# A two-layer attention tower: last scores in other banks a slot sooner, masked keys ahead of norms, late q and k ahead of v, another order of pixel loads

### What does this kernel compute?

```python
h = _L0_tok_ref(x, L0_tok_W)                      # (64, 49, 768) @ (768, 192)
h = _layernorm(h + _L0_attn_ref(h, ...))          # 12 heads of 16, causal, q @ rel added to the scores
h = _layernorm(h + _L0_ffn_ref(h, ...))           # routed qkv, 12 heads, no mask, output projection

def _L0_ffn_ref(x, ...):
    ...
    combine = combine.at[jnp.arange(t)[:, None], top_idx].add(top_w)
    hw = (jnp.einsum('td,erd->ter', xf, A) + ba) * combine[:, :, None]
    delta = (jnp.einsum('ter,eor->to', hw, Bm) + combine @ bb) * SCALING
    qkv = xf @ Wqkv.T + bqkv + delta
    ...
```

### What was edited?

It does six things. The scores of the last chain (63) are computed in slot 62 behind the transposes of chain 61, into banks 4 and 5 instead of 0 and 1, and its maximum, subtraction and exponential move into slot 62 as well; the one output projection that would fall in slot 62 moves to slot 63. On GpSimd, the masked keys of chain n+2 stand ahead of the norms of slot n where the block of q and k was projected before slot n. Where a block of the second layer is needed the slot after its projection, or is the last block (urgent), q and k are projected and copied ahead of v. Pixel block 2 is loaded from SyncE's queue ahead of add1, blocks 3 and 4 from ScalarE's after block 0's embedding. The embedding of slot 1 is split around the transposes, as it is in slots up to 0. The filler products go into bank 7 instead of 4.

```diff
-OUT2 = [n + 2 + (n + 2 in [m + 2 for m in DONE1]) for n in DONE2]
+OUT2 = [n + 2 + (n + 2 in [m + 2 for m in DONE1] + [len(CHAINS) - 2]) for n in DONE2]
...
+def urgent(b):
+    return SLOT2[first_use(b)] - QKV2[b] <= 1 or b == BLOCKS - 1
+LAST = len(CHAINS) - 1
+def score_bank(n):
+    return 4 if n == LAST else 0
...
+            sp.dma_start(xs[:, 2], x[2]).then_inc(x_loaded[2], 16)
             sp.dma_start(add1[:], add1_in).then_inc(add1_loaded, 16)
...
             for n in range(SLOTS):
+                layer, t = attention(n + 2)
+                known = bool(layer and (QKV1 if layer == 1 else QKV2)[block_of(t)] < n)
+                if known:
+                    block_diagonal(n + 2)
                 for b in out1(n):
                     normalise(L1, b, h[0:tokens(b), b, :])
                 for b in norm2(n):
...
-                block_diagonal(n + 2)
+                if not known:
+                    block_diagonal(n + 2)
...
             def scores(L, t, n):
                 if n > 0:
-                    pe.wait_ge(sub_ready, n)
+                    if n == LAST:
+                        pe.wait_ge(L2.qk_ready, BLOCKS)
+                        pe.wait_ge(L2.v_rows, BLOCKS)
+                    else:
+                        pe.wait_ge(sub_ready, n)
...
             def keep_busy(count):
-                pe.wait_ge(L2.qk_ready, BLOCKS)
+                pe.wait_ge(hw_ready, BLOCKS)
                 for _ in range(count):
-                    nc.tensor.matmul(ps[:, 4, 0:128], ident, ident, start=True, stop=True)
+                    nc.tensor.matmul(ps[:, 7, 0:128], ident, ident, start=True, stop=True)
...
-                split = bool(n <= 0 and turns(n))
+                split = bool(n <= 1 and turns(n))
...
                     transpose_probs(n - 1, bank3)
                     if n >= LAST:
                         keep_busy(3)
+                    if n == LAST - 1:
+                        scores(L2, attention(LAST)[1], LAST)
...
+                    if urgent(b):
+                        bank4 = project_qk2(b, bank4)
                     bank5 = project_v(L2, b, values2(b), bank5)
-                    bank4 = project_qk2(b, bank4)
+                    if not urgent(b):
+                        bank4 = project_qk2(b, bank4)
...
-                if layer and not fresh:
+                if layer and not fresh and n + 1 < LAST:
                     scores(L1 if layer == 1 else L2, t, n + 1)
...
-            for b in range(2, XS):
-                load_x(b)
...
                 nc.scalar.copy(h[0:k, b, :], ps[0:k, bank, 0:E]).then_inc(h_ready, 1)
+                if b == 0:
+                    for late in range(3, XS):
+                        load_x(late)
...
                 for b in qkv2s(n):
-                    take_v(L2, b, 0, SLOT2)
+                    if not urgent(b):
+                        take_v(L2, b, 0, SLOT2)
                     take_k2(b)
-                    if turns(n) or embeds(n):
+                    if turns(n) or embeds(n) or urgent(b):
                         take_q2(b)
+                    if urgent(b):
+                        take_v(L2, b, 0, SLOT2)
...
+                if n == LAST - 1:
+                    exponent(LAST)
...
-                if layer:
+                if layer and n < LAST:
                     largest(n)
                     subtract(n)
+                if n == LAST - 1:
+                    largest(LAST)
+                    subtract(LAST)
...
-                for b in out2(n):
-                    add_residual(L2, b)
+                if n != LAST:
+                    for b in out2(n):
+                        add_residual(L2, b)
...
                     scale_probs(n)
+                if n == LAST:
+                    for b in out2(n):
+                        add_residual(L2, b)
```

More of the change, by code:

```diff
@@ L138 @@
     spread(QKV1, 14 - 3, lambda b: (max(FIRST + 1, START[b] - 5, EMBED[b] + 1), max(FIRST + 1, START[b] - 2)))
-    spread(QKV2, 19, lambda b: (ROUTED[b] + 1, max(ROUTED[b] + 1, SLOT2[first_use(b)] - 2 + (SLOT2[first_use(b)] > len(CHAINS) - 6))))
+    spread(QKV2, 19, lambda b: (ROUTED[b] + 1, max(ROUTED[b] + 1, SLOT2[first_use(b)] - 2 + (len(CHAINS) - 6 < SLOT2[first_use(b)] < len(CHAINS) - 1))))
 embeds = by_slot(EMBED)
@@ L275, in build @@
         pt = [sb(f"pt{u}", [PP, 6, PP]) for u in range(2)]
-        mx = sb("mx", [PP, H])
+        mx = [sb(f"mx{u}", [PP, H]) for u in range(2)]
         psum = sb("psum", [PP, H])
@@ L547, in scores @@
                             last = nc.tensor.matmul(
-                                ps[s * PB:s * PB + S, half, m * T:(m + 1) * T],
+                                ps[s * PB:s * PB + S, score_bank(n) + half, m * T:(m + 1) * T],
                                 L.q[32 * half:32 * half + 32, m, at + s * S:at + (s + 1) * S],
@@ L634, in keep_busy @@
             def keep_busy(count):
-                pe.wait_ge(L2.qk_ready, BLOCKS)
+                pe.wait_ge(hw_ready, BLOCKS)
                 for _ in range(count):
-                    nc.tensor.matmul(ps[:, 4, 0:128], ident, ident, start=True, stop=True)
-            LAST = len(CHAINS) - 1
+                    nc.tensor.matmul(ps[:, 7, 0:128], ident, ident, start=True, stop=True)
             bank3 = bank4 = bank5 = bank6 = None
@@ L836, in _ @@
                     take_ht(b)
-                if n <= 0 and turns(n):
+                if n <= 1 and turns(n):
                     for b in embeds(n):
@@ L850, in _ @@
                 for b in qkv2s(n):
-                    take_v(L2, b, 0, SLOT2)
+                    if not urgent(b):
+                        take_v(L2, b, 0, SLOT2)
                     take_k2(b)
-                    if turns(n) or embeds(n):
+                    if turns(n) or embeds(n) or urgent(b):
                         take_q2(b)
+                    if urgent(b):
+                        take_v(L2, b, 0, SLOT2)
                 for b in turns(n):
                     take_v(L1, b, NB, SLOT1)
-                if not (n <= 0 and turns(n)):
+                if not (n <= 1 and turns(n)):
                     for b in embeds(n):
@@ L861, in _ @@
                     take_y(n - 1, u)
+                if n == LAST - 1:
+                    exponent(LAST)
                 if not turns(n) and not embeds(n):
                     for b in qkv2s(n):
-                        take_q2(b)
+                        if not urgent(b):
+                            take_q2(b)
                 for b in out1(n):
@@ L889, in _, with score_view @@
             dve.wait_ge(add1_ready, 1)
-            score_view = ps[0:PP, 0:2, 0:6 * S].rearrange("p b (h j) -> p b h j", j=S)
+            def score_view(n):
+                at = score_bank(n)
+                return ps[0:PP, at:at + 2, 0:6 * S].rearrange("p b (h j) -> p b h j", j=S)
             def probs_view(n):
@@ L900, in largest @@
                 dve.wait_ge(scores_done, n + 1)
-                nc.vector.tensor_reduce(mx[:].rearrange("p (b h) -> p b h", b=2), score_view, AX.X, ALU.max
+                nc.vector.tensor_reduce(mx[n % 2][:].rearrange("p (b h) -> p b h", b=2), score_view(n), AX.X, ALU.max
                                         ).then_inc(mx_ready, 1)
@@ L907, in subtract @@
                     dve.wait_ge(ptr_done[1], n - 1)
-                nc.vector.tensor_tensor(probs_view(n), score_view, spread(mx), ALU.subtract
+                nc.vector.tensor_tensor(probs_view(n), score_view(n), spread(mx[n % 2]), ALU.subtract
                                         ).then_inc(sub_ready, 1)
```

### What did one profiled run look like?

How to read it: one execution, slowest core, us unless ns; L and a number is a source line. 1 busy time by engine, 2 the same in 40 slices (tenths; PEclk the granted TensorE clock), 3 DMA queues, 4 the chain that set the end, 5 groups by cost and what they waited for, 6 DMA issues and landing times.

```text
span 393.8 us, 13738 instructions
## 1 busy us (share of the span) xinstructions
PE 374.1 (95%) x5312; PEld 327.7 (83%) x5312; DVE 303.0 (77%) x814; ACT 217.8 (55%) x692; POOL 126.0 (32%) x262
## 2 busy tenths in 40 slices
PE   5989999999999999999999999999999999898984
PEld 5778878988889888988898889888888988777874
DVE  7366678677777878987878888697788888697872
ACT  1245565655646646565655566655664665564542
POOL 1222431431323514232324333342324342323332
PEclk9999999999999999999999999999999999999999
DMA  8623421222132112320022201111011101111111
GB/s 265 230 59 102 136 54 20 71 54 50 17 75 55 25 28 69 100 59 9 17 67 68 67 8 29 19 29 21 21 18 30 27 21 19 19 32 17 27 30 37
DMA packets 49338, 20.68 MB, mean 53 GB/s; under 512 B 41262, under 2 KB 45713, under 8 KB 49274
## 3 DMA queue, kind: packets, MB, share of 16 engines
q1 hardware_dynamic: 45386, 10.04, 12.3%
q10 hardware_dynamic: 3888, 9.77, 7.7%
HBM read 12.57 MB, written 2.41 MB: 38 GB/s over the span
## 4 chain that ended last, share of the span: by engine, by line
PE 82%; DVE 5%; ACT 4%; issue 3%; DMA 2%; POOL 2%; SPq 1%; POOLq 0%; ACTq 0%; DVEq 0%
PE ps L474 11%; PE ps L547 9%; PE ps L574 9%; PE ps L585 7%; PE ps L559 6%; PE ps L596 5%; PE ps L524 4%; PE ps L528 4%; PE ps L526 4%; PE ps L597 4%; DMA add<-in_add 2%; PE ps L504 2%; PE ps L510 2%; PE ps L541 2%; PE ps L617 2%
## 5 line engine op out<-in xcount | busy, mean ns | idle before, releaser
L927 DVE TENSOR_REDUCE psum<-probs 113x12 f32<-113x588 f32 x64 | 48.7, 760 | 35.0 <-ACT probs L778 35.0
L792 ACT COPY pt<-ps 113x339 f32<-113x339 f32 x128 | 50.2, 445 | 34.7 <-PE ps L574 34.1
L901 DVE TENSOR_REDUCE mx<-ps 113x12 f32<-113x588 f32 x64 | 48.7, 761 | 18.4 <-PE ps L547 17.7
L429 POOL TENSOR_SCALAR shift<-mv,rstd 128x1 f32<-128x1 f32 (+1 forms) x50 | 14.0, 280 | 149.7 <-ACT rstd L827 149.7
L474 PE MATMUL ps<-tokw,xs 128*128 128x192 f32 (+1 forms) x300 | 56.3, 336 | 4.1 <-DMA tokw<-in_tokw 3.9
L418 POOL TENSOR_SCALAR kbd<-k,const 64x294 f32<-64x294 f32 x64 | 35.0, 557 | 65.1 <-ACT q L771 62.8
L474 PEld LDWEIGHTS ps<-tokw,xs 128*128 128x128 f32 (+1 forms) x300 | 48.9, 192 | 7.0 <-DMA xs<-in_x 4.3
L574 PE MATMUL ps<-const,probs 113*113 113x113 f32 x384 | 49.8, 266 | 3.0 <-DVE probs L936 2.5
L936 DVE TENSOR_TENSOR probs<-probs,rsum 113x588 f32<-113x588 f32 x64 | 49.8, 778 | 2.2
L908 DVE TENSOR_TENSOR probs<-ps,mx 113x588 f32<-113x588 f32 x64 | 49.4, 772 | 2.2
L574 PEld LDWEIGHTS ps<-const,probs 113*113 113x113 f32 x384 | 44.4, 178 | 7.4 <-issue 6.7
(11 more groups left out here) (93 smaller groups left out, 789.0 us busy)
## 6 DMA issues: line engine op xcount, KB each, us to landing
xs<-in_x ACTq DMA_DIRECT2D x23, 384.0 KB, 4.8
vbd<-vrow SPq DMA_DIRECT2D x160, 18.4 KB
out<-o SPq DMA_DIRECT2D x24, 96.0 KB, 1.7
tokw<-in_tokw ACTq DMA_DIRECT2D x3, 192.0 KB, 3.5
w<-in_w SPq DMA_DIRECT2D x1, 472.5 KB, 4.3
xs<-in_x SPq DMA_DIRECT2D x3, 128.0 KB, 3.3
xs<-in_x SPq DMA_DIRECT2D x1, 384.0 KB, 5.8
add<-in_add SPq DMA_DIRECT2D x1, 361.5 KB, 9.4
```

The lines of the kernel that those rows point to most:

```text
L792: nc.scalar.copy(pt[n % 2][:, 3 * half:3 * half + 3, :].rearrange("p g i -> p (g i)"), ps[0:PP, 2 + half, 0:3 * PP]).then_inc(pt_ready[hal ...
L901: nc.vector.tensor_reduce(mx[:].rearrange("p (b h) -> p b h", b=2), score_view, AX.X, ALU.max).then_inc(mx_ready, 1)
L927: nc.vector.tensor_reduce(psum[:].rearrange("p (b h) -> p b h", b=2), probs_view(n), AX.X, ALU.add).then_inc(sum_ready, 1)
```

### What were the times without the change?

| | |
|---|---|
| time, median of 3 runs | 397.36 us (395.19 to 398.04) |
| profiled execution, its own time | 395.62 us |
| profiled execution, its span | 393.8 us |
| TensorE (PE) busy | 374.1 us, 95% of the span |
| VectorE (DVE) busy | 303.0 us, 77% |
| ScalarE (ACT) busy | 217.8 us, 55% |
| GpSimd (POOL) busy | 126.0 us, 32% |
| chain that ended last, by engine | PE 82%, DVE 5%, ACT 4%, issue 3%, DMA 2%, POOL 2% |
| granted TensorE clock | 0.999 |

### What did the forecast say?

TensorE was taken to bound the kernel, so only its idle gaps and the tail could give time back. Opening 1.8 us, masked keys 2.1 us and tail zero sum to 3.9 us: 397.36 to 393.5 us, range 391.0 to 396.6.

### Did it help?

Run time went down by 1.0%.

The kernel after takes 392.31 us (median of 4 runs, 391.43 to 393.93) against 397.36 us before; the ratio is 0.9895, with a 95% interval of 0.9859 to 0.993, or 4.2 us less (2.8 to 5.6); the two medians as they stand lie 5.1 us apart, inside that interval. The profiled execution took 392.47 us, with a span of 390.7 us, 3.1 us under that of before.

The account below looks back on a forecast made before the run.

Parts of the forecast that it names:

- The opening: Start of the kernel: block 0's wait for weights (0.75 us) and slot 1's for VectorE's addition (1.05 us) go, 1.8 us.
- The masked keys and urgent projections: Scores waiting for GpSimd at 343.19 and 362.24 us: both waits counted whole, 0.95 + 1.17 = 2.1 us.
- The second of the three waits: Scores waiting for GpSimd's masked keys at 353.49 us: block neither known nor urgent, so it keeps its 0.52 us.
- The tail: After TensorE's last long work: sooner last softmax offset by slot 62's scaling 0.6 us later and two norms, counted zero.
- The way to slower: Masks delay norms and so three blocks' transposes, second norm holds tail, late loads starve opening: 399.4 us; slower by over 1%, 0.07.

### Why was the prediction right, and where its parts were not?

Forecast was 393.5 us, 391.0 to 396.6; measured were 392.31 us and a ratio of 0.9895 (2.8 to 5.6 us less, 4.2 by the ratio), against a sum of 3.9 us. **The main cause: TensorE bounds this kernel, and the change takes away four of its waits, two in the opening (0.75 and 1.05 us) and two for masked keys (0.95 and 1.17 us); at full clock that gives 2.0 us in the opening (1.9 us of it kept) and, with a sooner last softmax, 1.2 us from slot 56 on, 3.1 us at the end; the rest comes of the clock, which no longer falls behind the two waits for masked keys.** The direction, the range and the bound were right. That the sum came so near was in part luck: one term was too large by 1.4 us, another too small by 0.5 us, and the clock, worth about 1 us, was missing.

- **The opening, forecast 1.8 us: right, on a first wait that varies.** Loading two pixel blocks later and splitting one embedding around the transposes were counted by the two waits that they end, 0.75 and 1.05 us. With the loads alone the stretch from the first embedding to chain 1 is 1.11 us shorter, with the split as well another 1.07 us, and of 2.0 us 1.9 us are still there 310 us later, as TensorE is busy for 303.6 of the 308 us from 30 to 338 us. The wait for the weights was 0.75 us in the profile that the forecast read and 0.32 us in another of the same loads; over all profiles the two parts give 1.3 to 2.2 us.
- **The masked keys and urgent projections, forecast 2.1 us: mis-sized, 0.73 us in the trace.** Both waits went, as forecast, but each full length was counted where the next wait stood close behind. Ahead of chain 57 that was VectorE's softmax of chain 56: the transposes now wait 0.58 us for its probabilities, and the masks give 0.2 us. In slot 59 it was PSUM bank 4: q and k, now ahead of v, must wait until ScalarE has emptied that bank of block 24's transposed rows, a time that v's products (in bank 5) had filled. That takes back 0.64 us, and 0.5 us is left. With those rows transposed later, into bank 6, the scores of chain 60 came 0.5 us sooner again, and the end with them. The second of the three waits, which the forecast left standing, stood (0.52 us before, 0.57 us after).
- **The tail, forecast zero: nearly, 0.46 us.** The forecast held that the scaling of slot 62 is pushed back by about 0.6 us, so that the copy of y behind it hardly moves. Against the scores of chain 60 that scaling came 0.2 us later, and the copy 0.64 us sooner (19.24 us behind them instead of 19.88 us): before, it stood on ScalarE behind the last exponential, which now comes ahead of it by a slot. TensorE pays for it with the wait of 1.13 us ahead of the transposes of chain 62 (0.22 us before). The last softmax is done sooner, but its transposes stayed behind the output projection and its fillers. About 0.3 us is due to the sooner scores (31.40 us from chain 60's scores to the end without them, 31.10 us with them); with them alone, on the kernel before, there is no gain at all (31.62 us against 31.56 us), as q of the last block then comes too late. The loss was in the order, as forecast: with those transposes ahead of the projection and four fillers dropped, the end came 1.05 us sooner in the trace, which the times (392.21 us) don't show.
- **The clock: missing.** The page of before showed a granted clock of 0.999, and the forecast took the waits at their length. In 43 of 75 executions of the kernel before, the mean granted clock was 0.995 or less, and their median span is 2.2 us above that of the others. Three profiles caught it: behind waits of 0.95 and 1.17 us for masked keys the clock fell to half for 3.4 to 6.8 us. With those two waits filled by products that nothing reads, the scores were no sooner, and none of 12 executions had a low clock; with the waits taken away by the two parts of the change alone, again none of 12, and the time fell by 2.2 us (0.8 to 3.6) where its trace accounts for 0.9 us. The trace of the whole change holds 3.1 us, the ratio 4.2 us; the difference of about 1 us fits the clock, though its exact size is inside the interval.
- **The way to slower did not come.** Masks ahead of norms, at 1.0 us each, did not hold up the transposed rows: such waits of 0.25 and 0.41 us stand in both traces within 0.01 us, which fits that GpSimd waits for ScalarE's deviations far longer than a mask lasts (141.6 us in all after).

What stays open: how often each of the two waits alone brings the clock down. With only the longer one left, 2 of 7 executions were low; with only the shorter one, 1 of 8 and 1 of 5; with both, 43 of 75. The counts are too small to tell the two apart. Nor is it shown what sets these two apart from other standstills of TensorE: the 1.05 us in the opening stood in both kernels without those two waits, the one that filled them and the one that took them away (0 of 24 low), and the 1.13 us ahead of the transposes of chain 62 stands in the kernel after and in three later versions of it, of whose 21 executions together one had a low clock.

A version with the rows of block 24 moved to bank 6, the last transposes first, block 21's norm sooner and the last output projection in a bank of its own takes 389.67 us (ratio 0.9813, 0.9768 to 0.9859).

### What carries over to other kernels?

When a wait is removed from the engine that bounds, look up what stands one step behind it, a softmax on another engine or a bank that must be emptied, before its whole length is counted: here 2.1 us of waits gave 0.73 us. An operation moved ahead of another loses what the other one hid. And a profile with a full clock is one draw: list the clocks of all executions, since a gap of 1 us on a nearly full TensorE can cost more behind it than in itself, though not every gap of that length did.

### What did the runs show of the hardware that was not expected?

TensorE's granted clock fell from full to half behind a standstill of about 1 us, although the engine had been busy for nearly all of the stretch ahead of it (4.90 of 4.90 us in one case, 5.15 of 5.40 us in another), and the fall came 0.6 to 1.0 us after work had begun again. It stayed for 3.4 us in three cases (the third with the urgent projections alone, from about 344.8 to 348.2 us) and 6.8 us in one, and full work went on all the while; a pair of matmuls of one shape took 0.63 us instead of 0.39 us in it. The same waits, in the profiled execution of the kernel before, brought no fall, and waits of 1.05 us in the opening and 1.13 us near the end brought none in any profile. The Trainium skill (TensorE: Matmul & The Clock Gate, Part 1) says that the clock records of three kernels held only the two ratios half and full, never one between. The traces here agree, with 0.50 and 1.00 in all stretches that hold no edge.

The opening shifts the whole program from one profile to the next, with either order of the loads. The arrival of the last third of the embedding's weights makes 0 to 1.3 us of it. The products themselves make as much: one of the same shape took up to 0.66 us there and 0.33 us later, and the 18 ahead of the first transposes took 4.9 to 6.2 us in all beside their waits. The profile gives that stretch a granted clock of 1.00, so why they were slower stays open.
